# Attention with eight cores: the turned queries take another way through DRAM, and their scaling and transpose stand one step earlier

### What does this kernel compute?

```python
# x: (4, 1024, 256); 16 query heads of 128, one shared key/value head
xn = layernorm(x, g_norm)
q = xn @ Wq                                  # (4, 1024, 16*128)
k, v = split(xn @ Wkv)                       # 128 each
q = l2norm(q * 16.0) * 4.0                   # per head
k = l2norm(k) * 4.0
attn = softmax(einsum('bhid,bjd->bhij', q, k))
out = concat_heads(attn @ v) @ Wout          # (4, 1024, 256)
x = layernorm(x + layernorm(out, g_out))
h = silu((x @ w_gate) * s_gate) * ((x @ w_up) * s_up)   # int8 weights, 256 -> 1024
return layernorm(x + (h @ w_down) * s_down)             # 1024 -> 256
```

### What was edited?

For each head the transposed tile is written to the scratch as it stands, by one DMA of 256 KB instead of four of 64 KB, and read back by one DMA that does the permutation, in four pieces of 512 bytes a partition. The head's dimension then lies on the partitions in another order, so `k32` and, for the pairs transposed on TensorE, `q32` are written in that same order. In the schedule, `q_scale` of the two heads goes from steps 2 and 3 to steps 1 and 2. `q_turn` goes from the front of steps 3 and 4 to the end of the p-splits of steps 2 and 3. `qt_moved_evac` of head 0 stays in step 4 but goes from behind to ahead of the exponentials; that of head 1 goes from step 5 to step 6. `qt_moved_split` of head 1 goes from step 6 to 7. One weight cast goes from step 1 to step 3.

```diff
--- before.py
+++ after.py
@@ -56,7 +56,7 @@
 
 
     AT_Q, AT_DEN_ODD, AT_Y_ODD, AT_DEN_EVEN, AT_Y_EVEN = 0, 1, 2, 3, 6
-    AT_SCALE, AT_TURN, AT_MOVED, AT_QT = (2, 3), (3, 4), (4, 5), (5, 6)
+    AT_SCALE, AT_TURN, AT_MOVED, AT_QT = (1, 2), (2, 3), (4, 6), (5, 7)
 
     x_v = x.rearrange("(g p t) d -> g p t d", p=P, t=PT)
     wq_v = w_q.rearrange("(c p) (k n) -> k p c n", p=P, k=PAIRS)
@@ -313,11 +313,10 @@
                 sp.wait_ge(q_turned, 2 * (k - 1) + hd + 1)
                 if k >= 2:
                     sp.wait_ge(qt_lo, 2 * (k - 1) + hd + 1)
-                for i in range(QUADS):
-                    sp.dma_start(q_kept[hd].rearrange("(j a) (i n) -> i a j n", a=B, i=QUADS)[i],
-                                 q_turns[i * B:(i + 1) * B, hd, :].rearrange("a (j n) -> a j n", j=QUADS)).then_inc(qt_kept[hd], 16)
-                sp.wait_ge(qt_kept[hd], 16 * QUADS * k)
-                sp.dma_start(qT32[:, hd, :], q_kept[hd]).then_inc(qt_moved[hd], 16)
+                sp.dma_start(q_kept[hd], q_turns[:, hd, :]).then_inc(qt_kept[hd], 16)
+                sp.wait_ge(qt_kept[hd], 16 * k)
+                sp.dma_start(qT32[:, hd, :].rearrange("m (i n) -> m i n", i=QUADS),
+                             q_kept[hd].rearrange("(i a) (j n) -> (a j) i n", a=B, j=QUADS)).then_inc(qt_moved[hd], 16)
 
             wq_load(2)
             wo_load(2)
@@ -440,10 +439,15 @@
                     act.wait_ge(q_turned, 2 * (k - 1))
                 for hd in range(1 if k else 2):
                     act.activation(q_units(q_sq, k, hd), q_units(ps, k, hd), ACT.Square).then_inc(q_squared, 1)
-                act.activation(q32[:, :], ps[:, :], ACT.Copy).then_inc(q_copied, 1)
+                if by_pe(k):
+                    act.activation(q32[:, :].rearrange("p (u a j) -> p u j a", a=B, j=QUADS),
+                                   ps[:, :].rearrange("p (u j a) -> p u j a", a=B, j=QUADS), ACT.Copy).then_inc(q_copied, 1)
+                else:
+                    act.activation(q32[:, :], ps[:, :], ACT.Copy).then_inc(q_copied, 1)
 
             def q_scale(k, hd):
                 act.wait_ge(q_rnorm, q_step(k))
+                act.wait_ge(q_copied, k + 1)
                 for t in range(HT):
                     u = 2 * t + hd
                     ins = act.activation(q32[:, u * DH:(u + 1) * DH], q32[:, u * DH:(u + 1) * DH], ACT.Copy, scale=rnorm[:, u:u + 1])
@@ -509,16 +513,18 @@
                         out_split(2 * k)
                     if s == AT_Q:
                         q_evac(k + 1, ps_aux)
+                    if s == AT_MOVED[0]:
+                        qt_moved_evac(k + 1, 0)
                     exps(n)
                     if s in AT_SCALE:
                         q_scale(k + 1, AT_SCALE.index(s))
-                    if s in AT_MOVED:
-                        qt_moved_evac(k + 1, AT_MOVED.index(s))
+                    if s == AT_MOVED[1]:
+                        qt_moved_evac(k + 1, 1)
                     if s == 5:
                         wo_split(k + 1)
                     if k == 1 and s == 1:
                         act.wait_ge(f_loaded, 16 * F_DMAS)
-                    if k >= 1 and s in (1, 7) and 2 * (k - 1) + s // 6 < F_CASTS:
+                    if k >= 1 and s in (3, 7) and 2 * (k - 1) + s // 6 < F_CASTS:
                         cast(2 * (k - 1) + s // 6)
             k, n = PAIRS - 2, LAST - UH
             out_split(2 * k - 1)
@@ -601,9 +607,9 @@
 
                 dve.wait_ge(k_rnorm, i + 1)
                 dve.wait_ge(v_hi, i + 1)
-                kv = ps[:, :].rearrange("p (t n) -> p t n", n=2 * DH)
-                nc.vector.tensor_tensor(k32[:, half(i), :], kv[:, :, 0:DH],
-                                        k_rnorms[:, half(i)].unsqueeze(2).broadcast_to((P, HT, DH)), ALU.mult).then_inc(k_normed, 1)
+                k = ps[:, :].rearrange("p (t s j a) -> p t s j a", s=2, j=QUADS, a=B)[:, :, 0]
+                nc.vector.tensor_tensor(k32[:, half(i), :].rearrange("p t (a j) -> p t j a", j=QUADS), k,
+                                        k_rnorms[:, half(i)].unsqueeze(2).unsqueeze(3).broadcast_to((P, HT, QUADS, B)), ALU.mult).then_inc(k_normed, 1)
 
             def v_split(i, ps):
                 dve.wait_ge(v_hi, i + 1)
@@ -753,8 +759,6 @@
                         y_add(2 * k - 1)
                     if s == UH:
                         out_split(2 * k)
-                    if s in AT_TURN:
-                        q_turn(k + 1, AT_TURN.index(s))
                     if s in AT_QT:
                         qt_moved_split(k + 1, AT_QT.index(s))
                     if s == AT_DEN_EVEN:
@@ -762,6 +766,8 @@
                     if s == AT_Y_EVEN:
                         y_add(2 * k)
                     p_split(n)
+                    if s in AT_TURN:
+                        q_turn(k + 1, AT_TURN.index(s))
                     if s == 0:
                         sum_unit(2 * k, 2)
                     if s == 1:
```

### What does the profiler show before the change?

The page is one execution under the profiler, slowest core; times in us unless marked ns, Lnnn a source line. Parts: engine busy times, 40 slices in busy tenths (PEclk is TensorE's granted clock), DMA queues, the critical chain, the costliest instruction groups (busy, mean ns, idle before and its releaser), DMA issues.

```text
span 306.9 us, 4565 instructions; the slowest of 8 cores (300.4 to 306.9 us)
## 1 busy us (share of the span) xinstructions
PE 282.6 (92%) x1649; PEld 243.2 (79%) x1649; DVE 268.2 (87%) x431; ACT 202.6 (66%) x298; POOL 33.4 (11%) x57
## 2 busy tenths in 40 slices
PE   6988997999899989998999789998999999999991
PEld 4877875888688868876887578876899998989891
DVE  4886997979898989898989887898989998989795
ACT  2467894688688868886696567776767664434560
POOL 2361200020002000200020000100010000401122
PEclk9999998999999999999999979999999999999997
DMA  5760213100402040204020401022000000000011
GB/s 141 201 130 11 68 37 103 46 22 14 117 7 70 11 107 22 68 9 112 18 69 0 104 35 35 2 61 76 0 4 0 2 0 3 0 2 0 2 35 34
DMA packets 18663, 13.68 MB, mean 45 GB/s; under 512 B 4816, under 2 KB 16592, under 8 KB 18640
## 3 DMA queue, kind: packets, MB, share of 16 engines
q1 hardware_dynamic: 18368, 13.38, 16.5%
q10 hardware_dynamic: 272, 0.00, 0.0%
HBM read 9.71 MB, written 3.67 MB: 44 GB/s over the span
## 4 chain that ended last, share of the span: by engine, by line
DVE 35%; PE 31%; issue 10%; ACT 10%; DMA 8%; POOL 2%; SPq 2%; POOLq 0%; DVEq 0%; ACTq 0%
DVE p_lo L653 8%; PE ps_s L1055 7%; PE ps_out L1079 6%; DVE sum_a L664 5%; PE ps_aux L1029 5%; DMA qT<-q_kept 4%; DVE acc_y L696 4%; PE ps_aux L1098 4%; PE ps_s L1172 3%; ACT p L472 3%; ACT p_hi L473 3%; DMA q_kept<-q_turns 3%; DVE den L683 2%; SPq L317 2%; DVE q_turns L631 2%
## 5 line engine op out<-in xcount | busy, mean ns | idle before, releaser
L653 DVE TENSOR_TENSOR p_lo<-p,p_hi 128x1024 fp32r<-128x1024 f32 x60 | 72.7, 1214 | 17.7 <-ACT p_hi L473 17.5
L472 ACT ACTIVATE p<-ps_s 128x1024 f32<-128x1024 f32 x60 | 61.6, 1026 | 25.2 <-PE ps_s L1055 25.1
L1055 PE MATMUL ps_s<-qT_lo,kT_hi 128*128 128x512 f32 (+1 forms) x152 | 56.1, 369 | 10.5 <-DVE qT_lo L635 10.5
L473 ACT ACTIVATE p_hi<-ps_s 128x1024 fp32r<-128x1024 f32 x60 | 61.6, 1026 | 0.0
L1055 PE MATMUL ps_s<-qT_hi,kT_hi 128*128 128x512 f32 (+1 forms) x152 | 55.4, 364 | 0.0
L1055 PE MATMUL ps_s<-qT_hi,kT_lo 128*128 128x512 f32 (+1 forms) x152 | 55.2, 363 | 0.0
L1079 PE MATMUL ps_out<-p_hi,v_lo 128*128 128x512 f32 (+1 forms) x136 | 51.4, 378 | 0.0
L1079 PE MATMUL ps_out<-p_lo,v_hi 128*128 128x512 f32 (+1 forms) x136 | 50.1, 369 | 0.0
L1079 PE MATMUL ps_out<-p_hi,v_hi 128*128 128x512 f32 (+1 forms) x136 | 49.9, 367 | 0.0
L1055 PEld LDWEIGHTS ps_s<-qT_lo,kT_hi 128*128 128x128 f32 x152 | 29.1, 191 | 17.8 <-DVE qT_lo L635 13.1
L1055 PEld LDWEIGHTS ps_s<-qT_hi,kT_hi 128*128 128x128 f32 x152 | 29.1, 191 | 4.6
(11 more groups left out here) (167 smaller groups left out, 578.2 us busy)
## 6 DMA issues: line engine op xcount, KB each, us to landing
q_kept<-q_turns SPq DMA_DIRECT2D x48, 64.0 KB, 1.8
qT<-q_kept SPq DMA_DIRECT2D x12, 256.0 KB, 2.6
wq_raw<-in_L_attn_Wq_dram SPq DMA_DIRECT2D x8, 256.0 KB, 3.6
wo_raw<-in_L_attn_Wout_dram SPq DMA_DIRECT2D x8, 256.0 KB, 2.9
x_own<-in_L_attn_x_dram SPq DMA_DIRECT2D x2, 256.0 KB, 4.3
x_other<-in_L_attn_x_dram SPq DMA_DIRECT2D x2, 256.0 KB, 3.3
out_dram<-y SPq DMA_DIRECT2D x4, 128.0 KB, 1.7
wkv_raw<-in_L_attn_Wkv_dram SPq DMA_DIRECT2D x1, 256.0 KB, 5.3
```

The costliest lines, as they stand in the source:

```text
L472: act.activation(p32[n % NB][:, :], ps_s[n % 2][:, :], ACT.Exp, scale=SCALE)
L473: act.activation(p_hi[n % NB][:, :], ps_s[n % 2][:, :], ACT.Exp, scale=SCALE).then_inc(p_done, 1)
L653: nc.vector.tensor_tensor(p_lo[n % NB][:, :], p32[n % NB][:, :], p_hi[n % NB][:, :], ALU.subtract).then_inc(p_lo_done, 1)
L1055: ins = pe.matmul(ps_s[n % 2][:, j * (W // per):(j + 1) * (W // per)], kT[a][:, (j0 + j) * P:(j0 + j + 1) * P], qT[k % 2][w][:, hd, q], st ...
```

### How fast was the old version?

| | before |
|---|---|
| time of the profiled execution | 308.71 us |
| its span, slowest core (core 5) | 306.9 us |
| spans of the 8 cores | 300.4 to 306.9 us |
| granted TensorE clock, by core | 0.983 to 0.994 |
| PE busy | 282.6 us (92%) |
| DVE (VectorE) busy | 268.2 us (87%) |
| ACT (ScalarE) busy | 202.6 us (66%) |
| `p` and `p_hi`, the two exponentials of a unit | 1026 ns each |
| `q_kept<-q_turns` | 48 DMAs of 64 KB, 1.8 us from issue to landing |
| `qT<-q_kept` | 12 DMAs of 256 KB, 2.6 us from issue to landing |
| idle of PE before L1055, ended by `qT_lo` L635 | 10.5 us |
| idle of ACT before L454, ended by the DMA of `qT` | 25.8 us |

### Faster or slower?

New time over old: 1.1007, so slower.

The changed kernel takes 339.37 us (338.74 to 339.71, 4 runs) against 308.28 us for the kernel before, run beside it. The ratio is 1.1007, with a 95% interval of 1.0983 to 1.1031: 31 us slower. In some executions of these kernels the cores of one die show a lower granted clock and the time is some per cent longer; the ratios leave those out.

The account below looks back on a forecast made before the run. It took TensorE's 30.8 us cycle a pair, through head 0's transpose, DMAs and qT_lo to unit 8's scores, as the bound; 4.2 - 0.4, taken as 3.4 us a pair, made 20 us over six pairs: 328.5 us, between 319 and 335.

Parts of the forecast that it names:

- the side: Whole kernel: predicted slower, with chances of 0.92 for slower, 0.05 for faster and 0.03 for within 0.3%.
- That TensorE's wait would grow, and by which path: Main loop, landing of qT to scores of unit 8: qT_hi, two exponentials, p_lo, sum, qT_lo; 5.6 us instead of 1.4.
- The move: The two DMAs of head 0, transpose to landing: 5.5 us instead of 5.9, write 2.5 and read 3.0.
- The sum of the waits: TensorE's idle before unit 8's scores: 4.2 - 0.4, some 3.7 us a pair, 3.4 taken; six pairs make 20 us.
- The step that failed: Six pairs of the main loop: only 20 us of added TensorE idle counted, no slower products behind it.
- The way to a faster kernel: Move under 1.7 us or transpose much earlier: idle 10.5 us mostly goes, time 301 us; chance of faster 0.05.
- The earlier scaling and transpose: VectorE, steps 2 and 3: scaling gives nothing, as VectorE didn't wait for it; the transpose of head 0 doesn't move.

### Why the prediction had the side right and the size too small

**The main cause.** ScalarE's copy of the moved queries of head 0 was put ahead of the exponentials of unit 6, which until then ran while the DMAs were under way. ScalarE keeps its order, so in the third pair it stood 3.6 us for the landing, and the exponentials, `p_lo`, the sum and then `qT_lo` came behind it; TensorE waited for `qT_lo` with the scores of unit 8, the first that need the moved queries: 28.5 us in six pairs on core 5 instead of 10.5. With that one line put back, and all the rest of the change kept, the kernel took 0.991 of the time before; with that one line moved in the kernel before, and nothing else changed, 1.112.

**That TensorE's wait would grow, and by which path: right.** The prediction took the path from the transpose of head 0 through the two DMAs and `qT_lo` to the scores of unit 8 as what closes a pair, with the transpose itself at the same place. After the change the chain went just that way, with the two exponentials, `p_lo` and the sum of unit 6 in it. From the landing to the scores it predicted 5.6 us instead of 1.4, and 5.5 was measured.

**The move: right in sign, too small.** It was to take 5.5 us instead of 5.9; it took 5.2. The write of 256 KB landed 2.05 us after its issue, where 2.5 was estimated from a read of that size; the permuting read took 3.08, where 3.0 was estimated. (All of this is one pair, the third, of the slowest core.)

**The sum of the waits: right, and a little high.** Its terms, 4.2 and 0.4 us, give 3.8 a pair and not the 3.7 written; it took 3.4, or 20 us over six pairs. TensorE's idle ahead of the scores of unit 8 grew from 10.5 to 28.5 us on core 5, 18.0 us. With the idle filled by useless products, which leaves the order as it is, the kernel took 325.6 us, 1.0521 of the time of the kernel before run beside it, 16 us more.

**The step that failed: the products behind the idle were taken at their old speed.** The sum held the idle alone. Before, TensorE had a granted clock of 1.00 behind its idle of 1.5 us, and the six products of the scores took 1.64 us. After an idle of 4.8 us the granted clock was 0.50, which is 1.2 GHz instead of 2.4, and the same six took 2.93 us; the projection behind them took 1.4 to 2.6 us instead of 1.4. By the chains this is 11.7 us over the six pairs on core 5 and 12.2 on core 3. The kernel before had 3.0 us of the kind on core 5 already, in two pairs with a longer idle, called late pairs here (idles of 2.2 and 2.8 us, scores of 2.5 and 2.9), so 8.7 us are new, and TensorE's busy time grew by 8.5. With the 18.0 us of idle that is nearly all of the 28.3 us by which the core's span grew, where the prediction had the idle alone. The kernel took 339.4 us, above the range of 319 to 335. With the idle filled by useless products the kernel took 13.8 us less, with a granted clock of 0.993 or more on every core of the profiled execution. Core 5's span fell by 11.3 us with it, against the 11.7 of slow products counted above.

The trace of the kernel before showed the term. In its fifth pair, on core 5, the idle is 2.79 us:

```profile
177.27 0.79 PE L1055 MATMUL ps_s<-qT_lo,kT_hi 128*128 128x512 f32 x1 [2.79 <-DVE qT_lo L635]
```

The first product behind it takes 0.79 us where it takes 0.50 in the third pair, and the chain gives 2.93 us for the six of them where the second and third pair have 1.65 and 1.64. The prediction read one regular pair only.

The Trainium skill, "TensorE: Matmul & The Clock Gate", Part 1 on the HAM clock gate, states two levels of the clock, 1.2 and 2.4 GHz, and that activity is what lifts the lower one. The trace agrees: 0.50 and 1.00 were granted, products of 512 columns started 0.43 us apart at the lower level, where the page has 0.427, and products without any use kept the upper one. At the upper level they started 0.23 us apart, where the page has 0.216 for back-to-back products; the measured 0.23 is what counts here.

**The way to a faster kernel: not met.** The prediction said that the idle would mostly go if the move took under 1.7 us. It took 5.2 us, three times that. The new move by itself is a gain: alone it gave 0.9906 of the time before (0.9871 to 0.9941), and on core 5 most of that lies in the late pairs. In the regular pairs VectorE's work between the transpose and `qT_lo`, 6.4 us, takes longer than the shorter move and `qT_hi`, so that they shortened by 0.2 us only.

**The earlier scaling and transpose: right that they give nothing.** With both in place but the copy put back the ratio was 0.9914 (0.9872 to 0.9955); with the new move but neither of them it was 0.9906 (0.9871 to 0.9941).

### What carries over to other kernels?

On an engine that keeps its order, an instruction that waits for a DMA belongs behind the work that can run while the data is under way; before moving it, follow what comes behind it on that engine and then on the next one up to the engine that waits. When a sum lengthens an idle of TensorE, look in the same trace for the longest such idles there are, on several cores, read how long the products behind them took, and add that to the sum. A late pair in a trace is the cheapest experiment on this, so read all of the rounds, not one.

### What did the runs show of the hardware beyond that?

Behind the idles of 4.2 to 7.1 us the scores were slow in every pair of every core of the changed kernel and of the kernel before with only the copy moved. The clock also fell in part behind shorter idles: with VectorE's subtraction put ahead of the work on unit 6, 1.93 us of idle was followed by scores of 2.21 us and a granted clock of 0.68, while behind 1.2 to 1.5 us, on core 5 of the kernel with the new move alone, they took 1.65.

Between these the length of the idle didn't decide it. In the fifth pair of the kernel before, core 1 was idle 2.34 us and kept a granted clock of 1.00, with scores of 1.63 us; core 2 of the kernel with the subtraction put ahead kept 1.00 behind 3.29 us. In the kernel with the new move alone, core 2 had scores of 2.71 us and a clock of 0.55 behind 1.77 us. What decides it isn't shown here.

The writes in the new order cost more than the plain ones, by the groups of the changed kernel on core 5 (line, engine, out<-in, count, busy us and mean ns):

```profile
L443 ACT ACTIVATE q<-ps_s 128x1024 f32<-128x1024 f32 x1 | 2.1, 2077 | 0.0
...
L611 DVE TENSOR_TENSOR k<-ps_out,k_rnorms 128x512 f32<-128x512 f32 x1 | 1.1, 1074 | 0.1
```

In the kernel before the same two, which wrote neighbouring elements together, took 1035 and 691 ns. The elements now lie 16 bytes apart where they are written. Here they are a few instructions outside of the main loop. Core 5's reads of 256 KB in pieces of 512 bytes landed in 2.8 us (median), those in rows of 2 KB in 2.6. In the changed kernel the first head's write of 256 KB landed in 2.1 us in five of six pairs there, and the second head's, issued some 0.5 us into the first head's read, in 2.8 to 3.3.
